# W products inside the adjacency stream, diagonal masked on VectorE, pair matches in four banks, edge neighbours by two gathers and selector products

### What is the reference?

```python
# x (2048, 512), adj (2048, 2048) 0/1 with ones on the diagonal and about two other ones in a row
x = layernorm(x + L0(x, adj, pairs, Wq, Wk, bq, bk))
x = layernorm(x + L1(x, adj, adj))

def L0(...):   # 10000 pairs (sub, obj), 8 heads
    att = (q[sub] * k[obj]).sum(-1) / sqrt(DK)
    scores = zeros(HEADS, n, n).at[:, sub, obj].set(att)
    scores = where(adj == 0, -inf, scores); scores[:, i, i] = 1e-07
    return (softmax(scores, axis=2).sum(0) / HEADS) @ x

def L1(x, C, A):
    M = (A + A.T) * 0.5 + eye
    deg = M.sum(1); M = deg**-0.5 [:, None] * M * deg**-0.5 [None, :]
    return (C @ M) @ x
```

### What was edited?

- The diagonal is no longer cleared by GpSimd ahead of cast and search. ScalarE casts the tile as it lands (its row sum now contains the diagonal, which is taken off later), and then VectorE multiplies the 128x128 diagonal block with a mask and searches.
- GpSimd's program holds only list gathers, keys, then the adds of neighbour rows, first and second neighbour three tiles apart. The own rows' columns go to the second half of v32, so both halves of lbuf hold list gathers from the start; x is loaded from tile 7 on, scaled from tile 8 on, and the rows are added 12 tiles behind the search (9 before).
- The scaling of the lists is made at tile 12 and all eight W products are issued within tiles 13 to 15. ScalarE saves them in f32 (w_f now has eight slots); VectorE adds the diagonal term there during the matches.
- The matches rotate through four PSUM banks, with no W products between them.
- The eight gathers of the edges' neighbours (128 rows each, one a slot, six of them added in DMA) become two gathers of 128 rows that hold all slots of 32 edges; two small products and masks make the indices, and two selector products sum the rows. The kernel's fallback condition is at more than 32 live edges (128 before).

```diff
-SCALE_LAG = 5
-GATHER_LAG = 6
-ADD_LAG = 7
-SUM_LAG = 8
-V_LAG = 9
+LIVE_MAX = 32
+V_LAG = 12
+ADD_GAP = 3
...
-        w_f = sb("w_f", [P, NW, 2 * OWN], F32)
+        w_f = sb("w_f", [P, NT // 2, 2 * OWN], F32)
...
+        own_t = v32[:, NT // 2:NT, :].rearrange("p t d -> p (t d)").rearrange("p (b n) -> p b n", b=OT)
...
+        MATCH_BANKS = (0, 1, 4, 5)
+        ND = len(MATCH_BANKS)
...
-        LIST_ORDER = (0, 1, S0, S0 + 1, S1, S1 + 1, RS, RS + 1)
-        GATHER_AT = {3: S0, 6: S0 + 1, 7: S1, 9: S1 + 1, 10: RS, 12: RS + 1}
-        LIST_BUF = {S0: 1, S0 + 1: 0, S1: 1, S1 + 1: 0, RS: 1, RS + 1: 0}
-        SUM_AT = {4: 0, 5: 1, 6: S0, 8: S0 + 1, 9: S1, 11: S1 + 1, 12: RS, 14: RS + 1}
+        LIST_ORDER = (S0, S0 + 1, 0, 1, S1, S1 + 1, RS, RS + 1)
+        SUM_AT = {4: S0, 5: S0 + 1, 6: 0, 7: 1, 8: S1, 9: S1 + 1, 11: RS, 12: RS + 1}
...
             def load_tile(J):
                 if J >= NS:
-                    sp.wait_ge(cast, J - NS + 1)
                     sp.wait_ge(found, J - NS + 1)
                 sp.dma_start(stage[:, J % NS, 0:N], adj2[blk(J), 0, :]).then_inc(a_in[J % NS], 16)
 
             def load_x(c):
+                if c == NT // 4:
+                    sp.wait_ge(summed, OT + 2)
                 sp.dma_start(v32[:, 2 * c:2 * c + 2, :], x_tiles[:, 2 * c:2 * c + 2, :]).then_inc(x_in[c], 16)
 
             for J in range(OT):
@@ -379,13 +388,11 @@
             for J in range(OT, NS):
                 load_tile(J)
             for b in range(OT):
-                sp.dma_start(lbuf[:, 0, b * N:(b + 1) * N], adj2[blk(b), 1, :]).then_inc(l_in[b], 16)
+                sp.dma_start(own_t[:, b, :], adj2[blk(b), 1, :]).then_inc(l_in[b], 16)
             for J in range(NS, NT):
                 load_tile(J)
-                if J % 2 == 0:
-                    load_x((J - NS) // 2)
-            for c in range((NT - NS) // 2, NT // 2):
-                load_x(c)
+                if 7 <= J < 7 + NT // 2:
+                    load_x(J - 7)
...
-            def cut_diag(J):
-                pool.wait_ge(a_in[J % NS], 16 * (J // NS + 1))
-                pool.affine_select(stage[:, J % NS, blk(J)], stage[:, J % NS, blk(J)], [[1, P]], ALU.not_equal, 0.0,
-                                   base=0, channel_multiplier=-1).then_inc(cut, 1)
-
             def gather_list(k):
                 b = k % OT
...
-                if k == S0:
-                    pool.wait_ge(cleared, NG + 2)
+                if k < S1:
+                    pool.wait_ge(cleared, 3 + b)
                 else:
-                    pool.wait_ge(summed, LIST_ORDER.index(k) - 1)
-                pool.indirect_dma_start(lbuf[:, LIST_BUF[k], :], None, adj_both,
+                    pool.wait_ge(summed, LIST_ORDER.index(k - OT) + 1)
+                pool.indirect_dma_start(lbuf[:, b, :], None, adj_both,
                                         bass.IndirectOffsetOnAxis(ap=u32(idx), axis=0),
                                         bounds_check=N - 1, oob_is_err=False).then_inc(l_in[k if k < RS else k - S1], 16)
...
             def gather_x(t):
-                if t + 1 < NT:
-                    add_first(t + 1)
-                add_second(t)
-                gather_rest(t)
+                if t < NT:
+                    add_first(t)
+                if t >= ADD_GAP:
+                    add_second(t - ADD_GAP)
+                    gather_rest(t - ADD_GAP)
...
-            cut_diag(0)
-            for k in range(NG):
-                pool.memset(gbuf[:, k, :], 0.0).then_inc(cleared, 1)
-            cut_diag(1)
-            pool.memset(lbuf[:, 1, :], 0.0).then_inc(cleared, 1)
-            for J in range(OT, NT):
-                cut_diag(J)
-                if J == 3:
-                    pair_keys()
-                if J in GATHER_AT:
-                    gather_list(GATHER_AT[J])
-                if J == GATHER_LAG:
-                    add_first(0)
-                if J >= ADD_LAG:
-                    gather_x(J - ADD_LAG)
-
-            gather_x(9)
-            gather_x(10)
+            pool.memset(gbuf[:], 0.0).then_inc(cleared, 1)
+            for b in range(OT):
+                pool.memset(lbuf[:, b, :], 0.0).then_inc(cleared, 1)
+            gather_list(S0)
+            gather_list(S0 + 1)
+            pair_keys()
+            gather_list(S1)
+            gather_list(S1 + 1)
+            gather_list(RS)
+            gather_list(RS + 1)
+            pool.wait_ge(cleared, 2)
+            for t in range(14):
+                gather_x(t)
             split_w(0)
             split_w(1)
-            gather_x(11)
+            gather_x(14)
             split_u(0)
+            gather_x(15)
             split_w(2)
-            gather_x(12)
             split_w(3)
-            split_u(1)
-            gather_x(13)
+            gather_x(16)
             pool.wait_ge(pid_set, 1)
             pool.indirect_dma_start(e_pair[:], None, pairs,
                                     bass.IndirectOffsetOnAxis(ap=u32(e_pid[:, 0:1]), axis=0)).then_inc(pair_in, 16)
-            split_w(4)
-            gather_x(14)
+            gather_x(17)
+            gather_x(18)
             pool.wait_ge(idx_set, 1)
             for n, dst in enumerate((xi, xj)):
                 pool.indirect_dma_start(dst, None, x_pad,
                                         bass.IndirectOffsetOnAxis(ap=u32(e_idx[:, n:n + 1]), axis=0),
                                         ).then_inc(x_edges_in, 16)
-            gather_x(15)
+            split_w(4)
             split_w(5)
-            split_w(6)
-            split_w(7)
             pool.wait_ge(nbr_set, 1)
-            pool.wait_ge(w_mm, NT // 2)
             for s in range(2):
                 pool.indirect_dma_start(ge[:, s, :], None, x_pad,
                                         bass.IndirectOffsetOnAxis(ap=u32(e_nbr[:, s:s + 1]), axis=0),
-                                        ).then_inc(ge_in[s], 16)
-            for s in range(2, SLOTS):
-                pool.wait_ge(ge_in[s % 2], 16 * (s // 2))
-                pool.indirect_dma_start(ge[:, s % 2, :], None, x_pad,
-                                        bass.IndirectOffsetOnAxis(ap=u32(e_nbr[:, s:s + 1]), axis=0),
-                                        bounds_check=N - 1, oob_is_err=False, compute_op=ALU.add).then_inc(ge_in[s % 2], 16)
+                                        ).then_inc(ge_in, 16)
+            split_w(6)
+            split_w(7)
+            split_u(1)
...
-                    pe.wait_ge(w_out, n - 1)
+                    pe.wait_ge(w_saved, n - 1)
...
             def match(q):
-                if q >= 2:
-                    pe.wait_ge(hit_set, q - 1)
+                if q >= ND:
+                    pe.wait_ge(hit_set, q - ND + 1)
                 pe.wait_ge(sgn_out, q + 1)
-                pe.matmul(bank[:, 4 + q % 2, 0:QN], key_l[0:65, q, :], key_r[0:65, :], start=True, stop=False)
-                pe.matmul(bank[:, 4 + q % 2, 0:QN], l16[:], sgn[:, q, :], start=False, stop=True).then_inc(d_mm, 1)
+                pe.matmul(bank[:, b, 0:QN], key_l[0:65, q, :], key_r[0:65, :], start=True, stop=False)
+                pe.matmul(bank[:, b, 0:QN], l16[:], sgn[:, q, :], start=False, stop=True).then_inc(d_mm, 1)
...
+            def spread_live():
+                pe.wait_ge(expand_rhs, 1)
+                for s in range(2):
+                    last = pe.matmul(bank[:, 4, s * SLOTS:(s + 1) * SLOTS], expand[:, s, :], e_en16[:], start=True, stop=True)
+                last.then_inc(expand_mm, 1)
...
-                if J >= SUM_LAG:
-                    row_sums(J - SUM_LAG)
+                if J == 13:
+                    own_weights(0)
+                    own_weights(1)
+                if J == 14:
+                    own_weights(2)
+                    own_weights(3)
+                    own_weights(4)
+                if J == 15:
+                    own_weights(5)
+                    own_weights(6)
+                    own_weights(7)
+                if J >= V_LAG:
+                    row_sums(J - V_LAG)
             rest_lists(NB_ - 1)
-            own_weights(0)
-            own_weights(1)
             pe.wait_ge(tw_set, 1)
             pe.matmul(bank[:, 5, 0:P], bidiag[:], tw[:].rearrange("p t s -> p (t s)"), start=True, stop=True).then_inc(l_mm, 1)
             pe.wait_ge(l16_set, 1)
             for q in range(QP):
                 match(q)
-                if q % 3 == 2:
-                    own_weights(2 + q // 3)
+                if q % 4 == 3:
+                    row_sums(NT - V_LAG + q // 4)
             pe.wait_ge(live_set, 1)
             pe.matmul(bank[:, 4, 0:1], tri[:], live16[:], start=True, stop=True).then_inc(live_mm, 1)
-            row_sums(8)
+            row_sums(9)
             pe.wait_ge(hpe_set, 1)
             for s in range(LIVE_SLOTS):
                 at = LIVE_SLOTS - 1 - s
                 last = pe.matmul(bank[:, 4, 2:3], hpe[:, at:at + P], top[:, s:s + 1], start=(s == 0), stop=(s == LIVE_SLOTS - 1))
```

(180 more changed lines are left out.)

32 lines of the change are left out of this document (10 added, 22 removed).

### What did one profiled run look like?

The page is one execution under the profiler, slowest core; times in us unless marked ns, Lnnn a source line. Parts: engine busy times, 40 slices in busy tenths (PEclk is TensorE's granted clock), DMA queues, the critical chain, the costliest instruction groups (busy, mean ns, idle before and its releaser), DMA issues.

```text
span 295.4 us, 2914 instructions; the slowest of 8 cores (284.5 to 295.4 us)
## 1 busy us (share of the span) xinstructions
PE 137.0 (46%) x944; PEld 72.3 (24%) x944; DVE 169.2 (57%) x453; ACT 104.4 (35%) x141; POOL 148.1 (50%) x134
## 2 busy tenths in 40 slices
PE   0031024301353406364286676857049885179830
PEld 0021022100011102121264535532024432026310
DVE  6691089803494538679835565595287187508350
ACT  0779067602452315555131738100000405830101
POOL 6769913306581528588351069019858523592000
PEclk9999999999999999999997687977656999559995
DMA  7999999999999896554970022201426155520002
GB/s 178 276 345 317 343 319 298 341 309 286 281 253 302 257 320 188 110 91 86 305 192 6 0 33 45 34 2 33 73 34 141 30 75 61 90 33 0 0 4 77
DMA packets 14737, 45.54 MB, mean 154 GB/s; under 512 B 3806, under 2 KB 3806, under 8 KB 11921
## 3 DMA queue, kind: packets, MB, share of 16 engines
q0 software_dynamic: 7968, 18.91, 30.8%
q1 hardware_dynamic: 6748, 26.39, 26.8%
HBM read 53.65 MB, written 0.52 MB: 183 GB/s over the span
## 4 chain that ended last, share of the span: by engine, by line
DMA 26%; DVE 21%; PE 15%; issue 10%; POOL 8%; ACT 1%; POOLq 0%; DVEq 0%
DMA v<-in_x,nbr_u 16%; DMA s_list<-in_x,e_nbr 9%; PE bank L645 6%; DVE hit_u L1159 3%; DVE nbr_u L1029 2%; PE bank L661 2%; POOL v L460 2%; DVE w_f L1167 2%; POOL gbuf L479 2%; DVE s_list L1080 2%; POOL lbuf L521 1%; PE bank L754 1%; POOL lbuf L455 1%; DVE v L1124 1%; DMA e_pair<-in_pairs,e_pid 1%
## 5 line engine op out<-in xcount | busy, mean ns | idle before, releaser
L460 POOL DMA_INDIRECT v<-in_x,nbr_u x32 | 50.9, 1592 | 56.7 <-DMA v<-in_x,nbr_u 29.9
L859 ACT ACTIVATE a<-stage 128x2048 fp8e4<-128x2048 f32 x14 | 26.7, 1911 | 49.7 <-POOL stage L440 49.7
L632 PE MATMUL bank<-gbuf,spread 128*128 128x512 f32 x32 | 27.6, 965 | 26.1 <-DMA gbuf<-in_x,rest_i 26.1
L1029 DVE FIND_INDEX8 nbr_u<-eights,stage 128x8 uint32<-128x2056 f32 x16 | 36.7, 2294 | 0.0
L591 PE MATMUL bank<-ones_h,a 128*128 128x1 f16 x224 | 8.3, 167 | 52.7 <-ACT a L859 52.6
L1029 DVE MATCH_VALUE_LOAD nbr_u<-eights,stage 128x8 f32 x16 | 1.4, 86 | 50.8 <-POOL stage L440 50.7
L645 PE MATMUL bank<-r_list,s_list 128*128 128x128 f16 x256 | 22.5, 270 | 12.4 <-DVE w_f L1167 7.2
L645 PEld LDWEIGHTS bank<-r_list,s_list 128*128 128x128 fp8e4 x256 | 21.1, 126 | 15.7 <-DVE w_f L1167 10.3
L591 PEld LDWEIGHTS bank<-ones_h,a 128*128 128x128 fp8e4 x224 | 7.3, 105 | 64.9 <-ACT a L859 64.6
L479 POOL DMA_INDIRECT gbuf<-in_x,rest_i x16 | 18.5, 1157 | 4.3 <-issue 4.3
L516 POOL TENSOR_TENSOR w<-w_f,w 128x512 f16<-128x512 f32 x8 | 9.2, 1159 | 19.3 <-ACT w L874 19.3
(11 more groups left out here) (303 smaller groups left out, 325.4 us busy)
## 6 DMA issues: line engine op xcount, KB each, us to landing
stage<-in_adj SPq DMA_DIRECT2D x16, 1024.0 KB, 13.4
v<-in_x SPq DMA_DIRECT2D x8, 512.0 KB, 17.5
lbuf<-in_adj SPq DMA_DIRECT2D x2, 1024.0 KB, 18.1
stage<-in_wq_t SPq DMA_DIRECT2D x1, 1024.0 KB
stage<-in_wk_t SPq DMA_DIRECT2D x1, 1024.0 KB
v<-in_x,nbr_u POOLq DMA_INDIRECT x32, 7.0
out_dram<-x_own SPq DMA_DIRECT2D x2, 256.0 KB, 2.9
gbuf<-in_x,rest_i POOLq DMA_INDIRECT x16, 3.9
```

What stands on the lines that cost most here:

```text
L460: pool.indirect_dma_start(v32[:, t, :], None, x_pad, bass.IndirectOffsetOnAxis(ap=u32(nbr_u[:, t, s:s + 1]), axis=0), bounds_check=N - 1, ...
L632: pe.matmul(bank[:, 2 + t % 2, :], spread[:, t % 4, :], gbuf[:, t % NG, :], start=True, stop=True).then_inc(s_mm, 1)
L859: act.activation(dst, stage[:, J % NS, 0:N], ACT.Copy, accum_out=offdeg[:, J:J + 1], saturate=False).then_inc(cast, 1)
L1029: dve.max_index(nbr_u[:, J, :], eights[:, 0, :], stage[:, J % NS, :]).then_inc(found, 1)
```

### How fast was the old version?

| what | value |
|---|---|
| median of 3 runs | 298.95 us (296.51 to 299.0) |
| profiled execution: time, span of its slowest core | 297.18 us, 295.4 us |
| spans of the 8 cores | 284.5 to 295.4 us |
| granted TensorE clock, mean of the slowest core | 0.895 |
| busy: TensorE, VectorE, ScalarE, GpSimd | 137.0, 169.2, 104.4, 148.1 us |
| mean busy share of the DMA engines, 20 to 60, 60 to 100, 100 to 130, 130 to 150 us | 1.00, 0.96, 0.71, 0.79 |
| the same, 150 to 170 and 170 to 200 us | 0.18, 0.18 |
| granted clock, 0 to 150 us; 150 to 170, 170 to 200, 200 to 230, 230 to 260, 260 to 296 us | 1.00; 0.79, 0.84, 0.68, 0.84, 0.78 |
| VectorE: adding a tile of neighbour rows, its statistics | 0.68, 0.69 us |

### Did it help?

The edit saved 2.8% of the run time.

The changed kernel takes 289.5 us (median; 289.3 to 289.87) against 298.22 us of the kernel before on the same chip: ratio 0.972, 95% interval 0.967 to 0.977. That is 8.7 us faster, where 28 to 29 were forecast, and above the forecast range of 254 to 286 us.

What follows compares the result with a forecast made beforehand. DMA was taken to bound the span up to about 115 us, a serial program after it. Terms of 12 + 12 + 4 = 28 us took 299 to 271; predicted 270 us, range 254 to 286.

Steps and rivals of the forecast that it cites:

- scaling and products move into tiles 12 to 15, where TensorE has idle time: End of the stream, last search to matches: list scaling and W products move into the last tiles, 12 us off.
- Match stage, 41 us to 25 to 30: Matches, from near 152 to 193.2 us: without waits for W products about 41 us become 25 to 30, 12 us off.
- The edge stage hardly grows: Edge stage: row adds put into the match stage were partly late work before, so it hardly grows.
- Edge gathers, 7 us free and 2 to 3 taken back, 4 net: Edges' neighbours: two gathers end early, 7 us free; index products ahead of the scores take 2 to 3; 4 net.
- That the stream itself might end earlier, freed of GpSimd's order: Stream of tiles: it ends earlier, freed of GpSimd's order; the condition for the forecast's low side.
- The way to end slower, all row adds as one late chain that the closing product waits for: Put-off row adds end after the edges, lower clock in the last stage, about 304 us; slower in all 0.04.

### Why was the prediction wrong in size?

The direction was right: faster. The forecast was 270 us, as a sum of 12 us from the end of the stream, 12 from the match stage and 4 from the edge gathers; measured were 289.5 against 298.2.

**The main cause.** The W products inside the stream are in series with the neighbour search. With the same changed kernel and only the products put back between the matches, the time was 275.0 us, ratio 0.926 (0.919 to 0.932) to the kernel before, where the change as made has 0.972 (0.967 to 0.977). Everything else in the change together thus gains about 22 us (0.074 of 298), and the products' place in the stream costs about 14 of them (0.046 of 298). The measured 8.7 us are the difference.

**The step that failed: "scaling and products move into tiles 12 to 15, where TensorE has idle time", 12 us off.** The idle time was there, but program order gave the products the path. TensorE issues a tile's W products ahead of the row sum; VectorE's next search is written behind the row add that needs that sum, and ScalarE's next cast behind the save of the last product. The last search began at 142.6 us instead of 134.4 and the first hit at 161.7 instead of 156.2: 5.5 us lost instead of 12 won, a miss of 17.5 us, which is nearly all of the miss in the total (19.5); by the median of the eight cores the first hit came 7.1 us later. VectorE's idle time ahead of row adds rose from 3.1 to 33.2 us. With the same work and the products only put behind the row sums (and their saves one tile later), the last search came at 129 to 131 us over the cores and the time was 280.3 us, ratio 0.947. With all products behind the stream, wholly exposed in one piece of 15.2 us, it was 284.9, ratio 0.962: no slower than inside it. In the stream they made 20.9 us, as TensorE's granted clock was at 0.50 for a part of them and at 1.00 in the solid piece. The Trainium skill, in "PSUM — Partial Sum Buffer", section "Engine vs sequencer instructions", calls the queues of ScalarE, VectorE and GpSimd strict FIFO and says that matmuls complete in program order. By that rule the trace agrees: no row add, cast or row sum passed what stood ahead of it.

**Match stage, 41 us to 25 to 30, 12 us off: right in size, but not in its reason.** From first to last hit the slowest core took 36.3 us before and 25.6 after. The 41 us were counted from 152 us, where the hits begin only at 156.2. The gain was put down to the products' absence; but with the products back between the matches, and four banks and f32 saves kept, the stage took 25.5 us. With the products away and two banks it took 26.5 to 27.6. So either the products go or TensorE is free to run ahead; the change did both, and the first was not needed. The clock, besides, was no part of this term: on the slowest core of the kernel before some products ran at a granted clock of 0.50, and on the three cores whose clock was 0.99 to 1.00 from 157 to 185 us the stage took 32.0 to 32.1 us. So 4.3 of the 10.7 us depend on which clock the slowest core happened to have, and here luck helped the forecast.

**"The edge stage hardly grows": wrong by 3 to 4 us.** From the last hit to the arrival of the pair it took 22.7 us before and 21.8 after, but from the last hit to the edge weights 59.3 before and 65.3 after, 6.0 us more, of which 2 to 3 were forecast, for the index products. With the index products and the two gathers alone in the kernel before, the way from the neighbours to the weights took 29.0 us instead of 27.0; in the changed kernel it took 32.1. Most of that further difference is found where the granted clock was lower: the projection's 16 matmuls took 9.08 us (granted 0.50 in 228.5 to 232 us, 0.96 in 232 to 237.6) against 7.13 us before (granted 1.00), and the transposes ahead of them 1.92 us (granted 0.50) against 1.04 (granted 1.00). Why the clock was lower there no run shows.

**Edge gathers, 7 us free and 2 to 3 taken back, 4 net: right.** The way from the edge weights to the share product, which stands behind the gathers, fell by 8.2 us, from 11.3 to 3.1. Made alone in the kernel before, the two gathers gave 4.1 us (ratio 0.986, 0.981 to 0.991); put back to eight in the changed kernel they cost 4 to 5 (0.987 against 0.972).

**That the stream itself might end earlier, freed of GpSimd's order: hardly.** With no products in it the last search began at 128 to 131 us over the cores, before at 129 to 134; that is 2 to 3 us by the medians, and with the products in it the last search came later than before.

**The way to end slower, all row adds as one late chain that the closing product waits for:** it did not show. The last row add begins at 250.4 us on the slowest core, against 250.1 before, with three fewer made inside the stream.

What stays open: which of TensorE's order and ScalarE's order in the stream costs more, as one run changed both; and how the 22 us of the rest divide beyond the edge gathers' 4, and how much of them is the clock beyond the 4.3 us of the match stage. The scaling of the lists ahead of the stream's end probably has part in it: from the last search to the first hit it took 16.4 us with the products between the matches and 21.8 before. Only the edge gathers and the place of the products were timed by themselves.

### What carries over to other kernels?

Idle time of an engine is room for more work only if nobody waits for the next instruction of that engine: for each instruction put into a gap, look for the one written behind it, and who waits for that. Here 21 us of matmuls in an engine that was mostly idle delayed two other engines, and moving them behind the short product that others need, with their saves one tile later, gave back about 7 us. Where a stage has been widened with more buffers, ask what it can now hide before taking work out of it: the same products between the matches cost no time in the stage (25.5 us with them, 25.6 without).

### What did the runs show of the hardware?

A small operation of VectorE did not end before a run of GpSimd's subtracts had ended. In the kernel after, core 4:

```profile
187.89 5.30 DVE L1102 TENSOR_SCALAR spread<-iota,rest_f 128x128 f32<-128x128 f32 x1
188.63 4.47 POOL L523 TENSOR_TENSOR lbuf<-v,lbuf 128x512 f16<-128x512 f32 x4
```

The same instruction takes 0.28 us as the median of its 16; beside GpSimd's four subtracts it ends when they do, and nothing behind it on VectorE moves for 5 us. All eight cores show it, with 5.23 to 5.31 us. At the start of the span a cast on VectorE took 12.25 us, until GpSimd's clearing of buffers was done; in the kernel before, beside a single clearing of 2.22 us, the same cast took 2.30 us:

```profile
2.52 12.25 DVE L1035 CAST iota<-w 128x257 f32<-128x257 int32 x1 [1.42 <-POOL w L529]
...
7.66 6.96 POOL L534 MEMSET lbuf<- 128x4096 f32 x2
```

The Trainium skill, in "SBUF — State Buffer", section "SBUF: two separate sides", says that VectorE, for certain of its operations, and GpSimd share one pair of ports as an exclusive lock, not as split bandwidth, and that the one that comes second blocks fully for the whole instruction. The rows agree with it in that VectorE's instruction ends with GpSimd's work and not after a proportionate slowdown; they differ in that it lasts over several of GpSimd's instructions and not over one. That the ports are the cause was not tested, nor what these stalls cost in time; the kernel before has one of 3.62 us too.
